# First FFN layer computed transposed, from an expert matrix that ScalarE copies to a fixed place

**Profile.** The page is one execution under the profiler, slowest core; times in us unless marked ns, Lnnn a source line. Parts: engine busy times, 40 slices in busy tenths (PEclk is TensorE's granted clock), DMA queues, the critical chain, the costliest instruction groups (busy, mean ns, idle before and its releaser), DMA issues.

```text
span 545.6 us, 14507 instructions
## 1 busy us (share of the span) xinstructions
PE 417.8 (77%) x4855; PEld 311.7 (57%) x4871; DVE 327.9 (60%) x1107; ACT 211.5 (39%) x482; POOL 217.1 (40%) x313
## 2 busy tenths in 40 slices
PE   2768889998852999936467898989888874599990
PEld 2646668776641677723236566666666653376770
DVE  2554558988844454527774576668777665444543
ACT  1454745666510122201135657656755420022220
POOL 4132435555444143433456335525720444033340
PEclk9988989999755899985587999999999985599995
DMA  8999700000001111130000000000000000111115
GB/s 245 281 361 310 216 3 13 12 10 10 13 10 35 35 49 58 48 95 2 2 0 1 1 1 3 0 0 0 1 2 2 21 30 25 31 44 54 53 39 164
DMA packets 39328, 31.11 MB, mean 57 GB/s; under 512 B 3088, under 2 KB 35216, under 8 KB 39024
## 3 DMA queue, kind: packets, MB, share of 16 engines
q1 hardware_dynamic: 33520, 23.77, 15.0%
q0 software_dynamic: 2496, 5.13, 2.7%
q10 hardware_dynamic: 3264, 1.57, 1.0%
HBM read 15.31 MB, written 15.16 MB: 56 GB/s over the span
## 4 chain that ended last, share of the span: by engine, by line
PE 60%; DVE 16%; issue 7%; DMA 6%; ACT 6%; POOL 3%; SPq 1%; DVEq 0%; another core or an unknown queue 0%; POOLq 0%; ACTq 0%
PE S L1377 8%; PE bank L1392 7%; PE bank L1251 6%; PE S L1292 5%; PE S L1385 4%; PE S L1469 3%; PE bank L1268 3%; ACT E L967 3%; PE bank L1422 2%; PE S L1470 2%; PE bank L1482 2%; DVE nm L735 2%; PE bank L1278 2%; PE bank L1414 2%; PE bank L1211 2%
## 5 line engine op out<-in xcount | busy, mean ns | idle before, releaser
L1107 POOL DMA_INDIRECT slots<-yo,token x46 | 44.1, 958 | 91.4 <-DVE yo L676 90.7
L888 ACT ACTIVATE E<-S,nmax 128x256 f32<-128x256 f32 x128 | 59.0, 478 | 49.9 <-DVE nmax L524 49.9
L932 ACT ACTIVATE hT<-S 128x512 f32<-128x512 f32 x46 | 27.5, 597 | 107.7 <-PE S L1385 102.6
L1064 POOL TENSOR_TENSOR vs<-Va,rden 128x512 f32<-128x512 f32 x32 | 33.2, 1039 | 68.0 <-DVE rden L561 49.7
L967 ACT ACTIVATE E<-S 128x1536 f32<-128x1536 f32 x32 | 46.4, 1451 | 25.3 <-PE S L1473 25.3
L1377 PE MATMUL S<-W,xgT 128*128 x92 | 53.5, 666 | 1.3 <-DVE xgT L663 1.3
L735 DVE TENSOR_REDUCE nm<-bank 128x2 f32<-128x512 f32 x64 | 41.1, 683 | 16.0 <-remote 11.1
L1392 PE MATMUL bank<-W,hT 128*128 x368 | 48.5, 275 | 0.0
L524 DVE TENSOR_REDUCE nmax<-S 128x4 f32<-128x1024 f32 x32 | 39.0, 1218 | 15.8 <-PE S L1292 15.2
L1392 PEld LDWEIGHTS bank<-W,hT 128*128 128x128 f32 x368 | 44.7, 192 | 0.1
L1205 PE MATMUL bank<-cst,xnb 128*128 128x128 f32 x44 | 12.3, 377 | 37.1 <-DVE xnb L445 26.9
(11 more groups left out here) (177 smaller groups left out, 997.6 us busy)
## 6 DMA issues: line engine op xcount, KB each, us to landing
rows<-zeros SPq DMA_DIRECT2D x1, 8768.0 KB, 38.7
xg<-rows SPq DMA_DIRECT2D x46, 64.5 KB, 1.9
W<-in_L_ffn_W SPq DMA_DIRECT2D x1, 2048.0 KB, 10.2
b<-in_L_ffn_b SPq DMA_DIRECT2D x1, 2048.0 KB, 20.5
x<-in_L_attn_a_x SPq DMA_DIRECT2D x4, 256.0 KB, 3.6
yg<-in_select SPq DMA_DIRECT2D x1, 1024.0 KB, 9.0
yg<-slots SPq DMA_DIRECT2D x8, 128.0 KB, 3.3
yg<-slots ACTq DMA_DIRECT2D x8, 128.0 KB, 3.6
```

Source lines behind the costliest of these rows:

```text
L888: last = act.activation(E[:, hp, h, c, :], S[hp % 2][:, h, c * T:(c + 1) * T], ACT.Exp, bias=nmax[:, hp, k:k + 1], accum_out=den[:, hp, k: ...
L1064: pool.tensor_tensor(vs[:, q, :, :, :], v, r, ALU.mult).then_inc(a_vs, 1)
L1107: pool.indirect_dma_start(out=y_dram, out_offset=bass.IndirectOffsetOnAxis(token[:, turn_at, :], 0), in_=yo[:, turn_at % 2, :], in_offset=None
```

**Timings so far.**

- time, median of 3: 546.72 us (544.49 to 547.16)
- profiled execution, its own time: 547.44 us
- its span: 545.6 us
- mean granted TensorE clock: 0.874
- TensorE busy: 417.8 us (77%)
- VectorE busy: 327.9 us (60%)
- ScalarE busy: 211.5 us (39%)
- GpSimd busy: 217.1 us (40%)
- first layer-1 product of the first and last FFN stage, from the span's start: 175.4 us; 469.6 us
- from 200 to 220 us, in the first FFN stage: TensorE busy 19.59 of 20 us, VectorE 10.23, ScalarE 4.78, GpSimd 7.66, granted clock 1.00

**Task.**

```python
x = x + attn_a(layernorm(x))          # x: (8, 256, 128) float32
x = x + ffn(layernorm(x))
x = x + attn_b(layernorm(x))
x = x + ffn(layernorm(x))             # the same weights

def ffn(x, w_gate, b_gate, W1, b1, W2, b2):   # 8 experts, 128 -> 512 -> 128
    x_flat = x.reshape(b * t, d)
    probs = softmax(x_flat @ w_gate + b_gate)
    route_p, route_idx = max(probs, -1), argmax(probs, -1)
    h = relu(einsum('nd,edm->enm', x_flat, W1) + b1[:, None, :])
    y = einsum('enm,emd->end', h, W2) + b2[:, None, :]
    return (y[route_idx, arange(n)] * route_p[:, None]).reshape(b, t, d)
```

**Patch.** The four 128-column blocks of `W1[e]` become the stationary operand and `xgT` the moving one, so layer 1 gives the transposed hidden layer directly. The stationary operand is read from `W1s`, a double buffer at fixed addresses into which ScalarE copies the expert's matrix two slots ahead. The bias is now one value per partition; ScalarE evicts blocks 0 and 1 with bias and relu, VectorE blocks 2 and 3. The transposition of `hb` and one step of the pipeline go away. `b1` is loaded in another layout (128 x 32 values instead of a copy for every partition).

```diff
--- before.py
+++ after.py
@@ -114,7 +114,7 @@
 
         W1 = sb("W1", [D, NE, MLP])
         W2 = sb("W2", [P, NE, MC, D])
-        b1 = sb("b1", [P, NE, MLP])
+        b1 = sb("b1", [P, NE, MC])
         b2 = sb("b2", [P, NE, D])
         wg = sb("wg", [D, NE])
         bg = sb("bg", [P, NE])
@@ -151,7 +151,7 @@
         xg = sb("xg", [P, 2, W])
         token = sb("token", [P, TURN, 1], U32)
         xgT = sb("xgT", [D, 2, P])
-        hb = sb("hb", [P, 2, MLP])
+        W1s = sb("W1s", [D, 2, MLP])
         hT = sb("hT", [P, 2, MC, P])
         yo = sb("yo", [P, 2, D])
         yg = sb("yg", [P, NT, W])
@@ -219,7 +219,7 @@
             ffn.append({k: sem(f"f{n}_{k}") for k in
                         ("logits", "chain", "chain1", "chain2", "exp", "counts", "rank", "totals", "pos", "go",
                          "table", "padded", "scat0", "scat1",
-                         "in0", "in1", "xt", "xgT", "h", "hb", "ht", "hT", "y", "yo",
+                         "in0", "in1", "xt", "xgT", "w", "h", "hTa", "hTd", "y", "yo",
                          "out0", "out1", "x")})
         gathered = [sem(f"gathered{c}") for c in range(B)]
         bs = {k: sem(f"b_{k}") for k in
@@ -315,6 +315,10 @@
                 else:
                     chain.inc(eng.tensor_tensor(part(i, 2), view(rest2, i), part(i, 1), ALU.subtract))
             chain.wait()
+
+        def hidden(par, c):
+
+            return S4[:, 2 * par + c // 2, (c % 2) * P:(c % 2 + 1) * P]
 
         def slot_steps(eng, step, last):
 
@@ -362,7 +366,8 @@
             sp.dma_start(bg[:, :], bg_in.unsqueeze(0).to_broadcast([P, NE])).then_inc(w_loaded, 16)
             sp.dma_start(W1[:, :, :], W1_in.rearrange("e d m -> d e m")).then_inc(w_loaded, 16)
             sp.dma_start(W2[:, :, :, :], W2_in.rearrange("e (c p) d -> p e c d", p=P)).then_inc(w_loaded, 16)
-            sp.dma_start(b1[:, :, :], b1_in.unsqueeze(0).to_broadcast([P, NE, MLP])).then_inc(w_loaded, 16)
+            sp.dma_start(b1[:, :, :].rearrange("p e c -> p (e c)"), b1_in.rearrange("e (c p) -> p (e c)", p=P),
+                         allow_slow_non_contiguous=True).then_inc(w_loaded, 16)
             sp.dma_start(b2[:, :, :], b2_in.unsqueeze(0).to_broadcast([P, NE, D])).then_inc(w_loaded, 16)
             sp.wait_ge(pool_const, 1)
             sp.dma_start(flat.rearrange("(p k d) -> p k d", p=P, d=D),
@@ -652,9 +657,11 @@
                 dve.wait_ge(f["table"], 1)
 
                 def step(s, turn_at, held):
+                    par, before, e = turn_at % 2, held, None
+                    if live(s - 1) and before is None:
+                        before = dve.value_load(expert[0:1, bass.ds(s - 1, 1)], min_val=0, max_val=NE - 1)
                     if live(s):
                         e = dve.value_load(expert[0:1, bass.ds(s, 1)], min_val=0, max_val=NE - 1)
-                    par = turn_at % 2
                     if live(s + 1):
                         dve.wait_ge(f["xt"], s + 2)
                         waits(dve, f["h"], s)
@@ -663,20 +670,22 @@
                         dve.tensor_copy(xgT[:, 1 - par, :], pb[0][:, 0:P]).then_inc(f["xgT"], 1)
                     if live(s):
                         dve.wait_ge(f["h"], s + 1)
-                        waits(dve, f["ht"], s - 1)
-                        dve.tensor_tensor(hb[:, par, :], S4[:, par, :], b1[:, bass.ds(e, 1), :].squeeze(1), ALU.add
-                                          ).then_inc(f["hb"], 1)
-                    if live(s - 2):
-                        e2 = dve.value_load(expert[0:1, bass.ds(s - 2, 1)], min_val=0, max_val=NE - 1)
-                        dve.wait_ge(f["y"], s - 1)
+                        waits(dve, f["y"], s - 1)
+                        for c in range(MC // 2, MC):
+                            last = dve.tensor_scalar(hT[:, par, c, :], hidden(par, c),
+                                                     b1[:, bass.ds(e, 1), c:c + 1].squeeze(1), 0.0, ALU.add, ALU.max)
+                        last.then_inc(f["hTd"], 1)
+                    if live(s - 1):
+                        dve.wait_ge(f["y"], s)
                         if isinstance(s, int):
-                            waits(dve, f[f"out{par}"], 16 * ((s - 2) // 2))
+                            waits(dve, f[f"out{1 - par}"], 16 * ((s - 1) // 2))
                         else:
-                            dve.wait_ge(f[f"out{par}"], (s - 2 - par) * 8)
-                        dve.tensor_tensor(yo[:, par, :], pb[1 + par][:, 0:D], b2[:, bass.ds(e2, 1), :].squeeze(1),
+                            dve.wait_ge(f[f"out{1 - par}"], (s - 1 - (1 - par)) * 8)
+                        dve.tensor_tensor(yo[:, 1 - par, :], pb[2 - par][:, 0:D], b2[:, bass.ds(before, 1), :].squeeze(1),
                                           ALU.add).then_inc(f["yo"], 1)
-
-                slot_steps(dve, step, SLOTS + 1)
+                    return e
+
+                slot_steps(dve, step, SLOTS)
 
             def ffn_add(n, c):
 
@@ -924,15 +933,29 @@
 
                 f = ffn[n]
 
+                act.wait_ge(f["table"], 1)
+
+                def weights(s, par):
+                    e = act.value_load(expert[0:1, bass.ds(s, 1)], min_val=0, max_val=NE - 1)
+                    act.copy(W1s[:, par, :], W1[:, bass.ds(e, 1), :].squeeze(1)).then_inc(f["w"], 1)
+
+                weights(0, 0)
+                weights(1, 1)
+
                 def step(s, turn_at, held):
                     par = turn_at % 2
-                    if live(s - 1):
-                        act.wait_ge(f["ht"], s)
-                        waits(act, f["y"], s - 2)
-                        act.activation(hT[:, 1 - par, :, :], S4[:, 3 - par, :].rearrange("p (c t) -> p c t", c=MC),
-                                       ACT.Relu).then_inc(f["hT"], 1)
-
-                slot_steps(act, step, SLOTS)
+                    if live(s):
+                        e = act.value_load(expert[0:1, bass.ds(s, 1)], min_val=0, max_val=NE - 1)
+                        act.wait_ge(f["h"], s + 1)
+                        waits(act, f["y"], s - 1)
+                        for c in range(MC // 2):
+                            last = act.activation(hT[:, par, c, :], hidden(par, c), ACT.Relu,
+                                                  bias=b1[:, bass.ds(e, 1), c:c + 1].squeeze(1))
+                        last.then_inc(f["hTa"], 1)
+                    if live(s) and live(s + 2):
+                        weights(s + 2, par)
+
+                slot_steps(act, step, SLOTS - 1)
 
             norm_out(1, 6, 0, pb[1])
             norm_out(1, 7, 1, pb[1])
@@ -1355,11 +1378,11 @@
 
                 def step(s, turn_at, held):
                     par = turn_at % 2
-                    e, before, e2 = None, *(held or (None, None))
-                    if live(s - 2) and e2 is None:
-                        e2 = pe.value_load(expert[0:1, bass.ds(s - 2, 1)], min_val=0, max_val=NE - 1)
-                    if live(s):
-                        e = pe.value_load(expert[0:1, bass.ds(s, 1)], min_val=0, max_val=NE - 1)
+                    first = isinstance(s, int) and s == 0
+                    e = None
+                    if live(s - 1):
+                        e = pe.value_load(expert[0:1, bass.ds(s - 1, 1)], min_val=0, max_val=NE - 1)
+
                     def fetch():
                         if isinstance(s, int):
                             pe.wait_ge(f[f"in{1 - par}"], 16 * ((s + 1) // 2 + 1))
@@ -1368,33 +1391,29 @@
                         waits(pe, f["xgT"], s + 1)
                         pe.transpose(pb[0][:, 0:P], xg[:, 1 - par, 0:D], ident).then_inc(f["xt"], 1)
 
-                    first = isinstance(s, int) and s == 0
                     if live(s + 1) and not first:
                         fetch()
                     if live(s):
+                        pe.wait_ge(f["w"], s + 1)
                         pe.wait_ge(f["xgT"], s + 1)
-                        waits(pe, f["hb"], s - 1)
-                        pe.matmul(S4[:, par, :], xgT[:, par, :], W1[:, bass.ds(e, 1), :].squeeze(1), start=True, stop=True
-                                  ).then_inc(f["h"], 1)
+                        waits(pe, f["hTa"], s - 1)
+                        waits(pe, f["hTd"], s - 1)
+                        for c in range(MC):
+                            last = pe.matmul(hidden(par, c), W1s[:, par, c * P:(c + 1) * P], xgT[:, par, :],
+                                             start=True, stop=True)
+                        last.then_inc(f["h"], 1)
                     if first:
                         fetch()
                     if live(s - 1):
-                        pe.wait_ge(f["hb"], s)
-                        waits(pe, f["hT"], s - 2)
+                        pe.wait_ge(f["hTa"], s)
+                        pe.wait_ge(f["hTd"], s)
+                        waits(pe, f["yo"], s - 2)
                         for c in range(MC):
-                            last = pe.transpose(S4[:, 3 - par, c * P:(c + 1) * P],
```

(15 more changed lines are left out.)

**After the run.** Run time went down by 3.2%.

The changed kernel took 530.03 us (median of 5 runs, 525.27 to 531.13) against 545.58 us for the kernel before: a ratio of 0.9682, 95% interval 0.9648 to 0.9716, so 3.2% or 15.6 us faster.

A forecast was written before the change was run, and what follows sets the result against it. TensorE was taken to set the pace before, with register-load waits on VectorE or ScalarE holding slots near 2.05 us after. Saving 11.5 us in 46 slots and about 2 us from pipeline and seams gave 533 us, range 523 to 547.

The forecast's parts named there:

- TensorE sets the pace before: Expert loop of both FFN stages: before the change a steady slot is 2.30 us of TensorE work without a gap.
- TensorE's need after is 1.89 us per slot: FFN slot after the change: layer 1 0.89, layer 2 0.89 and fetch transposition 0.11 us on TensorE.
- VectorE turns the 1.89 into about 2.05 us: FFN slot: VectorE's cycle with one register load is 1.95 us; about 2.05 us per slot expected instead of 2.30.
- ScalarE may be as slow, 1.8 to 2.2 us, and at worst 2.7: FFN slot: ScalarE's two register loads, two evictions and weight copy cycle in 1.8 to 2.2 us, 2.7 with 1.1 us loads.
- About 2 us from the shorter pipeline and the seams: FFN stages: one pipeline step less and fewer register loads at the loop's seams save about 2 us.
- the one way to a slower kernel: FFN slots: ScalarE register loads of 1.1 us, little hidden, add 5.5 us, giving 552 us; chance of slower 0.12.
- 11.5 us for 46 slots at 0.25 us: FFN slots of both stages: about 2.05 us each instead of 2.30 saves 11.5 us.

**Why the prediction was right, and which of its terms were off.**

The forecast was 533 us; the kernel took 530.0 us, against 545.6 before. The main cause of the gain is that four transpositions per slot left TensorE, which set the pace of both FFN stages. With nothing but those transpositions put back into the changed kernel it took 540.7 us instead of 530.0 (546.2 for the kernel before on that chip). They are 0.44 us per slot, 46 slots, 20 us in all; about 11 us of them showed in this time. A second comparison, with the transpositions and the old load of `b1` both put back, gives 14 us (542.8 against 528.8). Most of the rest went to VectorE's wait for a register: with VectorE's register loads left out as well (biases of expert 0 for every slot) the kernel took 519.2 us, 8 to 11 us less than the changed kernel. Between the kernel with the transpositions back and the one without VectorE's register loads, on one chip, lie 21.5 us (20.0 by the ratios).

In what follows an eviction is an instruction that reads a layer-1 product out of PSUM into `hT`, yo is the VectorE instruction that adds the bias to the layer-2 result, token the next one on VectorE, and a seam the place where one pass of the unrolled loop of six slots ends and the next begins.

Step by step:

- **TensorE sets the pace before.** Right: there a steady slot was a chain of TensorE work of 2.30 us, and with the transpositions back it is again 2.33 us of TensorE alone.
- **TensorE's need after is 1.89 us per slot.** Right. Layer 1 in four products of 128 columns takes 0.89 us on the chain, against 0.86 for one of 512 columns. Without VectorE's register loads steady slots ran at just 0.89 + 0.89 + 0.11 us, one after the other.
- **VectorE turns the 1.89 into about 2.05 us.** Right in mechanism and size. The forecast took 0.97 us from yo to token as a fixed distance and got a cycle of 1.95 us for VectorE. The distance measured 0.99 us after the change and the two evictions 0.60 us as assumed; from one yo to the next 1.93 us passed where VectorE didn't wait for layer 2, and more where it did, as by 0.33 us in the slot before. The layer-1 products of four steady slots started 2.05 us apart on average (198.08 to 206.28 us). That the distance from yo to token is mostly the register load is shown by leaving the load out: it fell from 0.99 to 0.26 us.
- **ScalarE may be as slow, 1.8 to 2.2 us, and at worst 2.7.** This missed. ScalarE did not set the pace: between the seams it waited 0.45 to 0.97 us per slot for layer 1, and with one of its two register loads taken away six slots took 12.9 us, as in the changed kernel (12.9 and 13.1). It even kept up with slots of 1.89 us. Its evictions were longer than put down, 0.36 us and not 0.29, but its register loads cost the slots nothing. With that the one way to a slower kernel fell away.
- **About 2 us from the shorter pipeline and the seams.** Too small, by about 4 us; here the forecast also had the mechanism wrong in part. At the seam the excess over steady slots fell from 1.09 us (14.89 less six times 2.30) to 0.81 us (13.11 less six times 2.05), 1.7 us over six passes. At the end of a stage the forecast had the last scatter come earlier by one layer-1 product, 0.86 us. It came earlier by 2.25 us in each stage, 4.5 us in both: from the start of the last layer-1 product to the landing of the last scatter 7.15 us instead of 9.4.

What happened at the end of a stage is seen in the traces. The result of the last slot goes into the buffer of the last slot but two, so its yo waits until that slot's scatter has landed. In the chain of waits before:

```profile
233.79 0.30 DVE yo L676
...
234.88 2.22 DMA slots<-yo,token
...
237.30 0.30 DVE yo L676
...
238.38 2.23 DMA slots<-yo,token
```

The last layer-1 product started at 231.20 us there. After, in the timeline (L1402 is the last layer-1 product, L684 at 221.57 us the yo of the last slot but two and at 225.06 us the last one, L1130 their scatters):

```profile
221.23 1.13 PE L1402 MATMUL S<-xgT,W1s 128*128 128x128 f32 x8
221.57 0.28 DVE L684 TENSOR_TENSOR yo<-bank,b 128x128 f32<-128x128 f32 x1
...
222.64 0.96 POOL L1130 DMA_INDIRECT slots<-yo,token  x1 [1.35 <-DVE yo L684]
...
225.06 0.29 DVE L684 TENSOR_TENSOR yo<-bank,b 128x128 f32<-128x128 f32 x1 [1.38 <-DMA slots<-yo,token]
226.15 0.96 POOL L1130 DMA_INDIRECT slots<-yo,token  x1 [0.71 <-issue]
```

The wait for the landing is there in both kernels, and from the yo of the last slot but two to the last landing 6.8 us pass in both (233.79 to 240.61 us, 221.57 to 228.38 us). What moved is that yo: with one step less in the pipeline it comes 0.34 us after the start of the last layer-1 product instead of 2.59 us. After the change GpSimd is done with the scatter ahead of the last one 0.1 us after the last yo, so the two nearly tie for what the last scatter waits for. With transpositions and load both put back the kernel was still 3 us faster than before, and this part was there nearly whole (7.2 us instead of 9.4 in each stage).

The sum came out 3 us above the measured time (533 against 530.0 us). About 1 us of that is its starting point, 546.7 us from three runs where five gave 545.6; the gain was 15.6 us where 13.5 had been forecast. In the profiles the two FFN stages, from the first layer-1 product to the last landing, gained 18 to 19 us: 11.5 us for 46 slots at 0.25 us, 1.7 at the seams and 4.5 at the ends make 17.7. The whole kernel gained 15.6 and 17.2 us by the medians of its two measurements. The traces don't show where the difference went: the two executions first profiled, 547.4 and 525.3 us, lie 22 us apart, more than the medians, and the rest of the span moved by 2.5 us between two executions of one kernel.

Whether the smaller load of `b1` gives something stays open between 0 and 3 us. The first FFN stage began at 175.4 us and 176.3 us in two profiles with the wide load and at 172.4 to 174.0 us in four with the narrow one, but at 175.3 us and 175.7 us in the two last ones, one with and one without it. The granted TensorE clock in the attention stage varied too: from 40 to 60 us its mean lay between 0.83 and 1.00 in the eight profiles (1.00 is the upper of its two levels, 2.4 GHz, throughout; a lower mean has stretches below it), and for the changed kernel itself at 1.00 in one execution and 0.93 in the other, so a difference there can't be put down to the load (columns: stretch, its length, busy us and count of PE, PEld, DVE, ACT, POOL, granted clock, DMA share, GB/s). Before:

```profile
40.00:60.00 20.00, 16.01 (x302) 12.66 (x300) 11.89 (x29) 10.84 (x38) 5.50 (x8) 0.85 1.08 307
```

and after:

```profile
40.00:60.00 20.00, 14.83 (x354) 11.64 (x352) 11.76 (x32) 13.94 (x50) 7.21 (x10) 1.00 0.98 292
```

**What to carry to other kernels.**

Work taken from the engine that sets the pace pays only down to the cycle of the next engine, and that cycle holds time in which an engine is not busy: here VectorE was busy 10.6 of 20 us in the stage and yet held it back, through the distance from one instruction to the next across a register load. Measure such distances start to start in the timeline before, add up each engine's cycle with them, and take the largest. In this kernel the register load that follows VectorE's last wait of a slot was on the path (0.7 us each time); the same load on TensorE, which had products queued, and a second one on ScalarE, which waited anyway, cost the slots nothing. And where the last result of a stage waits for an earlier one to land, look at when that earlier one is ready: one pipeline step less brought the end of each stage 2.25 us nearer, not the 0.86 us of one product.

**What the runs showed of the hardware.**

A load of an integer from SBUF into a register of VectorE shows in its queue in two larger parts, here for line 664 of the changed kernel (ns min/median/max):

```profile
L664 DVEq FUSED_REGOPS  x52: 57/190/207, 172.5 to 507.4; - x52
L664 DVEq TENSOR_LOAD <-expert x46: 300/308/557, 171.9 to 507.1; - x46
```

Together with small steps and the wait for the semaphore they left VectorE idle for 0.7 us after yo. TensorE makes the same load in every slot (304 ns median) and loses nothing, since the chain of steady slots without VectorE's loads has no gap in it: the products of the slot go on while the number is loaded. The Trainium skill, "Advanced Engine Details and Errata", section "Sequencer Loop", says that other engine instructions can be read and queued while a control instruction is executed, and its section "Engine Queue Depths" gives 64 entries for TensorE and 8 for ScalarE and VectorE. By that rule the trace agrees on TensorE, with the 0 us lost per slot, and on VectorE, where the only work queued ahead of the load is yo, 0.29 us against 0.97 us until the next token; the depth of the queues themselves is shown by no run here.

ScalarE's eviction of 128 x 128 float32 from PSUM with a bias per partition took 364 ns and VectorE's 343 ns, two in a row 0.63 and 0.60 us. A 128 x 512 copy from SBUF to SBUF took ScalarE 618 ns.
